# Routed gate and up weights as stationary blocks from a ring of eight buffers, and router logits by token

## What was changed

The router weight is 8 columns wide instead of a padded 32, and is the moving operand: each token tile of the transposed x is the stationary one, so the logits come out by token in PSUM. The copy of the transposed logits, their four transposes and the second copy are gone, and VectorE reads the logits from PSUM.

In the routed stage the gate and up weights are stationary, in four blocks of 128x128, and the transposed tile moves. The hidden tile comes out transposed; the two transposes and the ScalarE copy are gone. Gate lies in banks 2 and 3, up in banks 4 and 5. The down matmul of a tile comes one turn earlier. The gate and up weights no longer lie in SBUF for all experts: SyncE reads the 23 expert numbers into registers and loads 256 KB for each tile, in both ffns, into a ring of eight buffers, eight of them ahead of the load of the sorted rows and 15 behind it.

```diff
@@ -35,6 +35,7 @@
 SLOT_TILES = TILES + E - 1
 LOAD = 4
 LOADS = -(-SLOT_TILES // LOAD)
+WEIGHTS = 8
 ROW = D + 1
 EPS = 1e-5
 KROWS = 64
@@ -58,10 +59,10 @@
         x = sb("x", [P, TILES, D], F32)
         wqkv = sb("wqkv", [D, 3 * D], F32)
         wo = sb("wo", [D, D], F32)
-        wgate = sb("wgate", [D, 32], F32)
+        wgate = sb("wgate", [D, E], F32)
         shgu = sb("shgu", [D, 2 * F], F32)
         shdn = sb("shdn", [P, 2, D], F32)
-        rgu = sb("rgu", [D, E * 2 * F], F32)
+        rgu = sb("rgu", [D, WEIGHTS, 2 * F], F32)
         rdn = sb("rdn", [P, E * 2 * D], F32)
         tab = sb("tab", [P, TAB_COLS], F32)
         tabb = sb("tabb", [P, TABB_COLS], BF16)
@@ -86,8 +87,6 @@
         neghalf = sb("neghalf", [P, TILES], F32)
         xn = sb("xn", [P, TILES, D], F32)
         xnT = sb("xnT", [D, N], F32)
-        lgT = sb("lgT", [P, 512], F32)
-        lg = sb("lg", [P, TILES, E], F32)
         top = sb("top", [P, TILES], F32)
         is_top = sb("is_top", [P, TILES, E], F32)
         first_top = sb("first_top", [P, TILES], F32)
@@ -114,8 +113,7 @@
         spare = sb("spare", [P, SLOT_TILES], I32)
         xgT = sb("xgT", [P, 2, P], F32)
         rsg = sb("rsg", [P, 2, F], F32)
-        rh = sb("rh", [P, 2, F], F32)
-        rhT = sb("rhT", [P, 2, 2, P], F32)
+        rhT = sb("rhT", [P, 2, F], F32)
         ys = sb("ys", [P, SLOT_TILES, D], F32)
         yg = xs[:, :, 0:D]
         xs_dram = nc.dram_tensor("xs_sorted", (SLOT_TILES * P, ROW), F32, kind="Internal").ap()
@@ -156,14 +154,16 @@
         consts_set, slots_set, slots_cleared = sem("consts_set"), sem("slots_set"), sem("slots_cleared")
         ln_stats, ln_rstd, xn_ready = sem("ln_stats"), sem("ln_rstd"), sem("xn_ready")
         xT_filled, xT_copied = sem("xT_filled"), sem("xT_copied")
-        lgT_filled, lgT_copied, lg_filled, lg_copied = (sem(n) for n in ("lgT_filled", "lgT_copied", "lg_filled", "lg_copied"))
+        lg_filled = sem("lg_filled")
         top_ready, tanh_ready, score_ready, onehot_ready = (sem(n) for n in ("top_ready", "tanh_ready", "score_ready", "onehot_ready"))
         rank_filled, slot_ready, xs_ready, scattered = (sem(n) for n in ("rank_filled", "slot_ready", "xs_ready", "scattered"))
         expert_ready = sem("expert_ready")
         sg_filled, su_filled, ssilu, sh_ready, sy_filled, sy_added = (sem(n) for n in ("sg_filled", "su_filled", "ssilu", "sh_ready", "sy_filled", "sy_added"))
         xg_loaded = sems("xg_loaded", LOADS)
-        gT_filled, gT_copied, gu_filled, rsilu, rh_ready = (sem(n) for n in ("gT_filled", "gT_copied", "gu_filled", "rsilu", "rh_ready"))
-        hT_filled, hT_copied, ry_filled, ys_ready = (sem(n) for n in ("hT_filled", "hT_copied", "ry_filled", "ys_ready"))
+        gT_filled, gT_copied, g_filled, up_filled, rsilu, hT_ready = (
+            sem(n) for n in ("gT_filled", "gT_copied", "g_filled", "up_filled", "rsilu", "hT_ready"))
+        ry_filled, ys_ready = sem("ry_filled"), sem("ys_ready")
+        gu_loaded = sems("gu_loaded", WEIGHTS)
         y_scattered, y_loaded = sem("y_scattered"), sems("y_loaded", CHUNKS)
         ffn_added, out_stored = sem("ffn_added"), sem("out_stored")
         dve_step, pool_step = sem("dve_step"), sem("pool_step")
@@ -246,11 +246,25 @@
 
             sp.wait_ge(slots_set, 1)
             sp.dma_start(xs_slots, xg[:]).then_inc(slots_cleared, 16)
-            sp.dma_start(rgu[:], rgu_in).then_inc(rw_loaded, 16)
             sp.dma_start(rdn[:], rdn_in).then_inc(rw_loaded, 16)
             sp.dma_start(wqkv[:], wqkv_in).then_inc(aw_loaded, 16)
             sp.dma_start(wo[:], wo_in).then_inc(aw_loaded, 16)
+            expert_regs = [sp.alloc_register(f"sp_expert{k}") for k in range(SLOT_TILES)]
             for n in range(2):
+
+                sp.wait_ge(expert_ready, n + 1)
+                sp.load(expert_regs, expert[0:1, :])
+                experts = [nc.sync.snap(r_, min_val=0, max_val=E - 1) for r_ in expert_regs]
+
+                def load_gate_up(j):
+
+                    g = n * SLOT_TILES + j
+                    if g >= WEIGHTS:
+                        sp.wait_ge(up_filled, g - WEIGHTS + 1)
+                    sp.dma_start(rgu[:, g % WEIGHTS, :], rgu_in[:, bass.ds(experts[j] * (2 * F), 2 * F)]).then_inc(gu_loaded[g % WEIGHTS], 16)
+
+                for j in range(WEIGHTS):
+                    load_gate_up(j)
 
                 sp.wait_ge(scattered, 16 * TILES * (n + 1))
                 for k in range(LOADS):
@@ -261,6 +275,9 @@
                     for k in range(LOADS):
                         sp.wait_ge(xg_loaded[k], 16)
                     sp.dma_start(xs_slots[:, :, D:ROW].bitcast(I32), spare[:].unsqueeze(2), allow_slow_non_contiguous=True).then_inc(slots_cleared, 16)
+
+                for j in range(WEIGHTS, SLOT_TILES):
+                    load_gate_up(j)
 
                 sp.wait_ge(y_scattered, 16 * SLOT_TILES * (n + 1))
                 yv = y_dram[0:N, :].rearrange("(c i p) d -> c p i d", p=P, i=CHUNK)
@@ -466,19 +483,13 @@
 
                 def turn(j, u, has):
                     if has(1):
-                        act.wait_ge(gu_filled, r + j + 2)
+                        act.wait_ge(g_filled, r + j + 2)
                         if r + j + 1 >= 2:
 
-                            act.wait_ge(rh_ready, r + j)
+                            act.wait_ge(hT_ready, r + j)
                         a.activation(rsg[:, 1 - u, :], bank[3 - u][:, 0:F], ACT.Silu).then_inc(rsilu, 1)
                     if has(3):
                         copy_gT(j + 3)
-                    if has(0):
-                        act.wait_ge(hT_filled, r + j + 1)
-                        if r + j >= 2:
-
-                            act.wait_ge(ry_filled, r + j - 1)
-                        a.copy(rhT[:, u, :, :].rearrange("p k s -> p (k s)"), bank[4 + u][:, 0:2 * P]).then_inc(hT_copied, 1)
 
                 copy_gT(0)
                 copy_gT(1)
@@ -601,16 +612,13 @@
                 normalise_chunk(n, CHUNKS - 1)
 
 
-                dve.wait_ge(lgT_filled, n + 1)
-                v_.tensor_copy(lgT[:], bank[7][:]).then_inc(lgT_copied, 1)
                 dve.wait_ge(lg_filled, n + 1)
-                src = bank[0][:].rearrange("p (c g k) -> p g c k", c=4, g=4)[:, :, :, 0:E]
-                st.link(v_.tensor_copy(lg[:].rearrange("p (g c) e -> p g c e", g=4), src))
+                lg = bank[7][:, 0:TILES * E].rearrange("p (i e) -> p i e", e=E)
                 lg_all = lambda a_: a_[:].unsqueeze(2).to_broadcast([P, TILES, E])
-                v_.tensor_reduce(top[:], lg[:], AX.X, ALU.max).then_inc(top_ready, 1)
+                v_.tensor_reduce(top[:], lg, AX.X, ALU.max).then_inc(top_ready, 1)
                 dve.wait_ge(top_ready, n + 1)
 
-                st.link(v_.tensor_tensor(is_top[:], lg[:], lg_all(top), ALU.is_equal))
+                st.link(v_.tensor_tensor(is_top[:], lg, lg_all(top), ALU.is_equal))
                 em8 = eminus8.unsqueeze(1).to_broadcast([P, TILES, E])
                 st.link(v_.tensor_tensor(is_top[:], is_top[:], em8, ALU.mult))
                 st.link(v_.tensor_reduce(first_top[:], is_top[:], AX.X, ALU.min))
@@ -668,10 +676,11 @@
                 def turn(j, u, has):
                     if has(1):
                         dve.wait_ge(rsilu, r + j + 2)
+                        dve.wait_ge(up_filled, r + j + 2)
                         if r + j >= 1:
 
-                            dve.wait_ge(hT_filled, r + j)
-                        v_.tensor_tensor(rh[:, 1 - u, :], rsg[:, 1 - u, :], bank[3 - u][:, F:2 * F], ALU.mult).then_inc(rh_ready, 1)
+                            dve.wait_ge(ry_filled, r + j)
+                        v_.tensor_tensor(rhT[:, 1 - u, :], rsg[:, 1 - u, :], bank[5 - u][:, 0:F], ALU.mult).then_inc(hT_ready, 1)
                     if has(-1):
                         dve.wait_ge(ry_filled, r + j)
                         v_.tensor_copy(ys[:, j - 1, :], bank[6 + (1 - u)][:, 0:D]).then_inc(ys_ready, 1)
@@ -834,7 +843,9 @@
                 if n == 0 and c == 0:
                     pe.wait_ge(gate_loaded, 16)
                 pe.wait_ge(xT_copied, n * CHUNKS + c + 1)
-                return mm(bank[7][32 * c:32 * c + 32, :], wgate[:], xnT[:, c * 512:(c + 1) * 512])
+                for i in range(c * CHUNK, (c + 1) * CHUNK):
+                    ins = mm(bank[7][:, i * E:(i + 1) * E], xnT[:, i * P:(i + 1) * P], wgate[:])
+                return ins
 
             def ffn(n):
                 if n == 0:
@@ -848,12 +859,7 @@
                         logits(n, c - 1)
                     if n == 0 or c == CHUNKS - 1:
                         turn_chunk(n, c)
-                logits(n, CHUNKS - 1).then_inc(lgT_filled, 1)
-
-                pe.wait_ge(lgT_copied, n + 1)
-                for c in range(4):
-                    ins = t_.transpose(bank[0][:, c * P:(c + 1) * P], lgT[:, c * P:(c + 1) * P], ident)
-                ins.then_inc(lg_filled, 1)
```

(33 more changed lines are left out.)

## What the kernel has to compute

```python
x = x + 0.5 * ffn(layernorm(x))
x = x + attention(layernorm(x))
x = x + 0.5 * ffn(layernorm(x))

def ffn(x):                                   # x: (2048, 128); F = 256, E = 8 experts
    shared_out = swiglu(x, shared_gate, shared_up, shared_down)
    logits = x @ gate_w.T                     # (2048, 8)
    top_id = argmax(logits, axis=-1)
    score = sigmoid(max(logits, axis=-1))
    xs = x * score[:, None]
    routed_out = sum over e of swiglu(where(top_id == e, xs, 0), r_gate[e], r_up[e], r_down[e])
    return shared_out + routed_out
# swiglu(x, wg, wu, wd) = (silu(x @ wg.T) * (x @ wu.T)) @ wd.T
```

## The kernel as it stood

| what | value |
|---|---|
| time, median of 3 (lowest to highest) | 395.7 us (392.44 to 402.19) |
| profiled execution: its own time / its span | 398.21 us / 396.4 us |
| granted TensorE clock, mean of the span | 0.903 |
| busy share of the span: TensorE, VectorE, ScalarE, GpSimd | 77%, 54%, 51%, 44% |
| chain that ended last: TensorE, issue, GpSimd, ScalarE, VectorE | 43%, 14%, 12%, 11%, 8% |
| first ffn: logits complete, slots ready, sorted rows asked for | 23.2, 30.9, 53.6 us |
| first routed stage, first transpose of a tile to first row block back by token | 58.6 to 104.9 us |
| second ffn: logits complete, slots ready, sorted rows asked for | 303.3, 311.0, 333.5 us |
| second routed stage, first transpose to last result scatter | 343.4 to 385.6 us |
| load of all routed gate and up weights, 2,048 KB, from issue to landing | 18.8 us |
| most that the DMA queues moved in one of the 40 slices of the span | 261 GB/s |

### One profiled run, no edit

The page is one execution under the profiler, slowest core; times in us unless marked ns, Lnnn a source line. Parts: engine busy times, 40 slices in busy tenths (PEclk is TensorE's granted clock), DMA queues, the critical chain, the costliest instruction groups (busy, mean ns, idle before and its releaser), DMA issues.

```text
span 396.4 us, 6398 instructions
## 1 busy us (share of the span) xinstructions
PE 304.8 (77%) x2082; PEld 182.9 (46%) x2104; DVE 215.1 (54%) x565; ACT 200.2 (51%) x443; POOL 173.3 (44%) x311
## 2 busy tenths in 40 slices
PE   1879679998045779898989898988866982899950
PEld 0235366665012455565646464644532542566640
DVE  7435123333146868797878787979443511343322
ACT  1136114555024459797979797967630811154420
POOL 3206795556354627354545443412111473045550
PEclk9999989999656689999999999999995796899985
DMA  7961152111400000000000000000000013301117
GB/s 224 186 261 33 55 157 32 41 43 45 119 0 1 2 0 2 2 2 2 0 2 2 2 0 3 2 2 0 2 2 0 20 53 97 92 27 41 40 49 212
DMA packets 24272, 18.38 MB, mean 46 GB/s; under 512 B 4944, under 2 KB 22608, under 8 KB 23984
## 3 DMA queue, kind: packets, MB, share of 16 engines
q1 hardware_dynamic: 21744, 12.84, 12.6%
q0 software_dynamic: 2496, 5.13, 3.6%
HBM read 10.26 MB, written 7.71 MB: 45 GB/s over the span
## 4 chain that ended last, share of the span: by engine, by line
PE 43%; issue 14%; POOL 12%; ACT 11%; DVE 8%; another core or an unknown queue 5%; DMA 4%; SPq 1%; POOLq 0%; DVEq 0%; ACTq 0%
PE bank L820 32%; POOL y_by_token L306 9%; PE bank L972 6%; ACT kT L502 3%; ACT probs L495 3%; ACT qT L511 2%; DVE sh L631 2%; DMA xs<-y_by_token 2%; PE bank L829 2%; DVE negmax L709 1%; PE bank L1024 1%; ACT pvs L539 1%; DMA y_by_token<-ys,xg 1%; DMA x<-in_x 1%
## 5 line engine op out<-in xcount | busy, mean ns | idle before, releaser
L709 DVE TENSOR_REDUCE negmax<-bank 128x2 f32<-128x512 f32 x128 | 84.1, 683 | 18.6 <-PE bank L820 17.1
L495 ACT ACTIVATE probs<-bank 128x512 f32<-128x512 f32 x128 | 69.4, 601 | 21.6 <-PE bank L820 21.4
L306 POOL DMA_INDIRECT y_by_token<-ys,xg x46 | 44.6, 970 | 48.0 <-issue 27.6
L820 PE MATMUL bank<-qT,kT 128*128 128x256 bf16 x256 | 48.8, 277 | 3.0 <-ACT qT L511 1.5
L297 POOL DMA_INDIRECT xs_sorted<-xs,slot x32 | 31.5, 985 | 41.2 <-DVE slot L651 32.0
L820 PE MATMUL bank<-rgu,xgT 128*128 x92 | 47.3, 596 | 0.7 <-ACT xgT L465 0.7
L820 PE MATMUL bank<-kT,qT 128*128 128x512 bf16 x106 | 41.5, 394 | 5.5 <-DVE negmax L709 3.0
L674 DVE TENSOR_TENSOR rh<-rsg,bank 128x256 f32<-128x256 f32 x46 | 19.4, 421 | 44.9 <-ACT rsg L473 44.9
L820 PE MATMUL bank<-xnT,shgu 128*128 128x512 f32 x64 | 36.6, 718 | 0.0
L473 ACT ACTIVATE rsg<-bank 128x256 f32<-128x256 f32 x46 | 17.6, 383 | 36.9 <-PE bank L820 36.9
L502 ACT COPY kT<-bank 64x1024 bf16<-64x1024 bf16 x32 | 32.2, 1005 | 7.3 <-PE bank L972 6.7
(11 more groups left out here) (107 smaller groups left out, 503.3 us busy)
## 6 DMA issues: line engine op xcount, KB each, us to landing
xg<-xs_sorted SPq DMA_DIRECT2D x10, 258.0 KB, 4.4
rgu<-in_rgu SPq DMA_DIRECT2D x1, 2048.0 KB, 18.8
xs<-y_by_token SPq DMA_DIRECT2D x8, 256.0 KB, 3.8
xs_sorted<-xg SPq DMA_DIRECT2D x1, 1483.5 KB
x<-in_x SPq DMA_DIRECT2D x4, 256.0 KB, 3.6
rdn<-in_rdn SPq DMA_DIRECT2D x1, 1024.0 KB, 15.2
out_x<-x SPq DMA_DIRECT2D x4, 256.0 KB, 2.4
y_by_token<-ys,xg POOLq DMA_INDIRECT x46
```

The source lines that it names most:

```text
L306: g.indirect_dma_start(y_dram, bass.IndirectOffsetOnAxis(ap=xg[:, j, D:ROW].bitcast(U32), axis=0), ys[:, j, :], None, bounds_check=N + SLO ...
L495: a.activation(probs[:, h % 8, :], stbank[st_bank(i, h)][:], ACT.Exp, scale=float(DH) ** -0.5).then_inc(exp_done, 1)
L709: v_.tensor_reduce(negmax[:, w, t, h0 + 2 * pair:h0 + 2 * pair + 2], sbank[k % 2][:].rearrange("p (a s) -> p a s", a=2), AX.X, ALU.max, ne ...
L820: return t_.matmul(o_, l, r, start=start, stop=stop, **k)
```

## Expected

TensorE was taken to bound the routed stage, with the router also on the path. Savings of 9.5 us (routed tiles) and 6.5 us (router), loads hidden, sum to 16 us: 380 us, range 368 to 392.

## Timing with the edit

Slower: a run takes 3.2% more time than it did.

The changed kernel takes 408.99 us, median of 10 runs (403.17 to 412.97), against 396.26 us (392.44 to 402.19) on the same chips: a ratio of 1.0316, 95% interval 1.0251 to 1.0381. It is slower by about 12.5 us, where 16 us less were forecast.

A forecast was written before the change was run, and what follows sets the result against it.

The forecast's parts named there:

- These I take to be hidden: Routed weights: the 46 added loads of 256 KB, asking about 120 GB/s where 261 was reached, add no time.
- Step 1, the tile: Routed stage, bound by TensorE: a tile takes about 1.42 us for 1.63, so 46 tiles save about 9.5 us.
- GpSimd's scatter, 0.97 + 0.30 us, stays below that: Routed stage: GpSimd's scatter per tile takes less than the tile's new 1.42 us.
- Step 2, the router: Router, both ffns: copies and transposes save 2.2 us each, shorter logits 3.5 in all; of 7.9 us, 6.5 counted.
- Step 3, the loads: Routed weights: eight loads have the scatter's 20 us, 15 more move 3.8 MB in some 32 us; all hidden.
- the shared expert also stalls behind something else: Shared expert after the router: its other stall is why only 6.5 of the router's 7.9 us were counted.
- The rival: Routed stage: loads disturb scatter and stalled engines, or come late at 2.35 us a tile; about 411 us, slower 0.08.

## Looking back

### Why the prediction was wrong

**The outcome.** The forecast was 380 us (368 to 392), faster; the change measured 408.99 us, slower by 3.2%. The step that failed first is "These I take to be hidden", said of the 46 weight loads, which the sum gave no time at all; with all weights resident the kernel took 13.7 us less (ratio 0.997 in place of 1.0316). The main cause is where the first eight weight loads of each ffn were put. SyncE asks for them while GpSimd scatters the rows by slot and the shared expert runs on TensorE, ScalarE and VectorE. In that stretch TensorE's semaphore signals reach VectorE and ScalarE late even in the kernel before (3.3 us, and then 6.2 us, in the first ffn); with the eight loads the signal of a matmul that ended at 38.88 us arrives at 50.15, 0.4 us after the scatter is over. TensorE runs out of work at 42.5 us, stands still for 11 us, and resumes at the lower level of its clock (granted 0.50 to 54 us, 0.70 from 54 to 63), so that the routed stage starts at 62.9 us instead of 58.7 although the slots were ready 2.5 us sooner. With the same loads asked for behind the scatter and nothing else moved, the kernel took 397.35 us, ratio 1.0054 in place of 1.0316. With the ring and its loads added alone to the old kernel it took 404.12 us, ratio 1.0139. From the slots to the first routed transpose it takes 34.0 to 35.3 us in every kernel with loads in that stretch, and 27.8 to 32.5 us in every kernel without. Forecast and result are 28.5 us apart: 13.7 for the loads, 14.0 for the routed tile and 0.8 for the router, as the steps below have them.

**Step 1, the tile.** The forecast was that two transposes go, that the four stationary blocks cost as much as one wide matmul, and that a tile so takes 1.42 us for 1.63 and 46 tiles save 9.5 us. The rate was right: 1.45 us for a tile wherever TensorE runs freely. The saving was not there: 23 result copies span 37.6 and 37.3 us in the two ffns instead of 34.4. The step that failed is "GpSimd's scatter, 0.97 + 0.30 us, stays below that". It has the time, but at a scatter each 1.45 us TensorE's signals queue up, by up to 2.3 us (the signal of a gate matmul that ended at 78.05 us came at 80.36), ScalarE and VectorE start late, and TensorE stops; at each 1.63 us with the old matmuls they did not. With GpSimd's scatters held back until all tiles were done, the tiles ran at 1.45 us and the span was 30.2 us, so 4.2 us an ffn, 8.5 in both, would have been saved. The stationary blocks seem to have some share in it: with resident weights and two wide matmuls in their place, at nearly the same cadence (1.42 us), the span was 33.5 and 34.4 us instead of 36.1 and 35.5, one profiled execution of each. Counted in kernel time, with resident weights the new router and the new routed stage give 0.997, the router alone 0.9856, so the stationary weights cost some 4.5 us instead of saving 9.5; the intervals of the two ratios just touch (0.9921 to 1.0019, 0.9779 to 0.9933), so the size of that cost is uncertain, and that nothing near 9.5 us was saved is not.

**Step 2, the router.** The forecast was 6.5 us. Alone it gave 5.7 us (391.54 us, ratio 0.9856), so the size was about right (2.7 to 8.8 us by its interval), but not its parts. The two copies and the transposes were worth 4.17 - 1.92 = 2.25 us, as forecast. The logits of a chunk were to fall from 1.91 to 1.2 us, an estimate for which no row was given; they took 1.88. Each is now eight instructions of 8 columns with a load of a 128x128 block before each, 0.235 us apiece. Sixteen instructions of 128 columns take as much each after TensorE's long idle time (3.78 us from 53.74, 0.236 us apiece), and so did those of the kernel before (3.68 us from 49.78, 0.230 apiece), both at a granted clock of 0.50: the number of blocks counts there, not the columns, and the row of the kernel before was there to be read. (The prediction called this the slow clock, and the pace fits that: 512 columns took 1.91 us there and about 0.86 in the routed stage, at 1.00. The granted clock itself is not on record for the logits: the first clock record of the profile before starts at 32.8 us, and the 1.00 that it lists for 8 to 27 us stands for no record.) Two times 2.25 us are 4.5 of the 5.7. In the profiled executions the slots came 2.9 and 2.6 us sooner, and the hold-up behind them was 1.6 us longer in the first ffn and 4.7 shorter in the second; the remaining 1.2 us can't be put down to one of these.

**Step 3, the loads.** "These I take to be hidden" rested on bandwidth alone: 3.8 MB in 32 us. For bandwidth it holds: in the changed kernel TensorE idled 0.2 us in all ahead of the gate and up matmuls of the first ffn's 23 tiles, and none of it is put down to a load. It failed on the eight loads that the sum had given "the scatter's 20 us to land". Their packets were through by 43.1 us, and they had delayed something else. The prediction had seen that "the shared expert also stalls behind something else", took 1.4 us off the router's gain for it and asked no more; the profile before said "remote" for 11.07 us ahead of one add of the second ffn, on a kernel that has one core, and in that line lay the clue.

```profile
330.46 0.69 DVE L638 SCALAR_TENSOR_TENSOR x<-bank,x 128x512 f32<-128x512 f32 x1 [11.07 <-remote]
```

**The rival.** The prediction's sentence on the other side, with a chance of 0.08 for slower, named loads that disturb the scatter and the stalled engines, or come late, and priced 411 us by lateness. That 409 came out is luck, as the price was for the wrong half: no tile waited for its 256 KB.

**Against the Trainium skill.** The page "TensorE: Matmul & The Clock Gate", section "The cost: per-tile semaphore tail", says that increments by matmuls serialise, at a measured 26.3 ns each. The trace agrees in kind when the queue runs out: signals 0.03 to 0.06 us apart. Seven queued signals would by that page be late by some 0.18 us, an estimate; 2.3 us were measured, so increments of that cost in a row don't explain the delay. The page "DMA: Bandwidth & Descriptors", section "SWDGE vs HWDGE vs iDMA", says that DMAs from GpSimd and those from SyncE feed different queues of the same 16 DMA engines, which go round between them. The trace agrees in so far as both kinds move packets side by side: the 16 engines were busy 98% from 38 to 42 us with the eight loads, 15% with resident weights. GpSimd's scatters were issued each 1.28 us in both cases. Whether sharing the engines has to do with TensorE's signals, no run here shows.

**What stays open.** The runs show when the signals are late (GpSimd's indirect DMAs close behind one another, more so with weight loads beside them, and perhaps somewhat more with more small matmuls) and what it costs. The ends of TensorE's matmuls are modelled in this profile and the signals are recorded, so a matmul that itself completed late could not be told from a signal that travelled late. Which path or queue the signals may share with the DMAs was not tested, and a slot scatter spread in time was not tried. Of the 12.5 us, 10.4 went with the place of the eight loads; the other 2.1 us fit the routed stage's hold-ups less the router's gain, but were not split further. Why the clock between the two ffns was granted lower in the kernels with stationary blocks (0.87 to 0.89, against 0.90 with the router alone and 0.91 with two wide matmuls) is open too.

### What to carry to other kernels

A wait that the profile puts down to another core on a one-core kernel was here each time a signal that came late: compare when the matmul ended with when its waiter started before calling that time somebody's work. Weight prefetch was not free where it overlapped GpSimd's indirect DMAs and engines that hand over to one another every microsecond or two. Try it behind the scatter: there all the loads cost 3.3 us against resident weights, instead of 13.7. Delays in a hand-over cost twice when TensorE stands still, as its clock was at the lower level when it resumed. A faster matmul stage brings the indirect DMAs closer together, so ask of every period what else runs at it.

### What was not expected of the hardware

TensorE's semaphore signals, 0.01 to 0.02 us behind their matmuls in quiet stretches, arrived up to 11.3 us late in the first ffn of the changed kernel (38.88 to 50.15 us) although TensorE itself was idle from 42.5 us on and the last packet of the eight loads was moved by 43.1; they came 0.4 us after GpSimd's series of indirect DMAs, one each 1.28 us, was over, and in the second ffn 2.5 us after it. In the routed stage the queued signals came 0.7 to 1.5 us apart and then within 0.03 to 0.06 us of one another. TensorE's own records show nothing of it: it executes its matmuls at the full rate, 0.11 us each, until it has to wait for an engine that was told late.
